# Head weights transposed behind the up-projection, first exponents and spreads sooner, in a nine-layer tower on one core

## The diff under test

TensorE's transposes of the head weights go from before the shifts of the later layer's biases to behind the up-projection (`f0_mm`), into banks 5 and 0 instead of 6 and 7. ScalarE's copies of them move behind the two gelu evictions, and the load of the exponent's table moves ahead of them. The wait for the 18 copies moves from ahead of the gather to ahead of the eight-head attention. `every_token(7, f0_b2)` moves ahead of the fillers, 13 fillers become 10, one filler is dropped, and later fillers write bank 4. In the eight-head attention ScalarE takes the first exponent ahead of the values' first two evictions; VectorE spreads heads 0 and 1 right after the first normalization, and heads 2 and 3 ahead of the second.

```diff
--- before.py
+++ after.py
@@ -513,10 +513,18 @@
             evac(att0[:, :, :], tiles(4, P), "s0_mm", 1, "sig_ready", ACT.Sigmoid)
             table_for(ACT.Gelu_apprx_tanh)
 
+            centre(hs[1], "x2")
+            evac(xt[1][0:D, :], bank[2][0:D, :], "x2_tr", 1, "x2t_ready")
+            for c in range(2):
+                evac(ht[:, 0, c, :], bank[3 + c][:, :], "f0_mm", c + 1, "f0_ready", ACT.Gelu_apprx_tanh,
+                     bias=cols128[:, c:c + 1])
+
+
+            table_for(ACT.Exp)
             act.wait_ge(sem("heads_tr"), 1)
             act.wait_ge(*nth("pads_zeroed"))
             hv = lambda ap: ap.rearrange("p (h d) -> p h d", h=HEADS4)
-            tr = lambda i: bank[6][0:D, i * D:(i + 1) * D].rearrange("p (h d) -> p h d", d=HD)
+            tr = lambda i: bank[5][0:D, i * D:(i + 1) * D].rearrange("p (h d) -> p h d", d=HD)
             for slot, i in ((0, 0), (1, 0), (2, 1), (3, 2), (4, 3), (5, 4)):
                 act.activation(hv(wt[0:D, slot, :])[:, :, 0:HD], tr(i), ACT.Copy).then_inc(sem("heads_w"), 1)
 
@@ -527,25 +535,17 @@
                 .then_inc(sem("heads_w"), 1)
             for rep in range(2):
                 two = lambda ap: ap.rearrange("p (k r d) -> p k r d", k=2, r=2)[:, :, rep, :]
-                k3, v3 = (bank[6][0:D, i * D:i * D + 32].rearrange("p (k d) -> p k d", k=2) for i in (5, 6))
+                k3, v3 = (bank[5][0:D, i * D:i * D + 32].rearrange("p (k d) -> p k d", k=2) for i in (5, 6))
                 act.activation(two(wt[0:D, 7, :])[:, :, 0:HD], k3, ACT.Copy).then_inc(sem("heads_w"), 1)
                 act.activation(two(wt[0:D, 8, :])[:, :, 0:half], k3[:, :, half:HD], ACT.Copy, scale=-1.0)\
                     .then_inc(sem("heads_w"), 1)
                 act.activation(two(wt[0:D, 8, :])[:, :, half:HD], k3[:, :, 0:half], ACT.Copy)\
                     .then_inc(sem("heads_w"), 1)
                 act.activation(two(wt_v3[0:D, :])[:, :, 0:HD], v3, ACT.Copy).then_inc(sem("heads_w"), 1)
-            act.activation(router_t[0:D, :], bank[6][0:D, 7 * D:7 * D + NE], ACT.Copy).then_inc(sem("heads_w"), 1)
-            act.activation(wo_t[:, :, :], bank[7][:, 0:2 * D].rearrange("p (i o) -> p i o", i=2), ACT.Copy)\
+            act.activation(router_t[0:D, :], bank[5][0:D, 7 * D:7 * D + NE], ACT.Copy).then_inc(sem("heads_w"), 1)
+            act.activation(wo_t[:, :, :], bank[0][:, 0:2 * D].rearrange("p (i o) -> p i o", i=2), ACT.Copy)\
                 .then_inc(sem("heads_w"), 1)
 
-            centre(hs[1], "x2")
-            evac(xt[1][0:D, :], bank[2][0:D, :], "x2_tr", 1, "x2t_ready")
-            for c in range(2):
-                evac(ht[:, 0, c, :], bank[3 + c][:, :], "f0_mm", c + 1, "f0_ready", ACT.Gelu_apprx_tanh,
-                     bias=cols128[:, c:c + 1])
-
-
-            table_for(ACT.Exp)
             centre(hs[2], "x3")
             evac(x3_twice[:, :], bank[2][:, :], "x3_tr", 1, "x3t_ready")
             for c in range(4):
@@ -555,8 +555,9 @@
                     evac(kt1[:, c, :], bank[2 + c % 2][:, :], "k1_mm", c + 1, "k1_by_act", ACT.Identity,
                          bias=cols128[:, COL_K + c:COL_K + c + 1])
             for half in range(2):
-                for q in (2 * half, 2 * half + 1):
-                    evac(v1[:, q, :], bank[q][:, :], "v1_mm", q + 1, "v1_ready")
+                if half:
+                    for q in range(Q):
+                        evac(v1[:, q, :], bank[q][:, :], "v1_mm", q + 1, "v1_ready")
                 blocks = slice(16 * half, 16 * half + 16)
                 evac(cexp[:, blocks, :], comp[:, blocks, :], "a1_shifted", half + 1, "a1_exp", ACT.Exp,
                      scale=1.0 / 8.0)
@@ -909,14 +910,16 @@
             for h in (4, 5):
                 compact(h, 4 + h % 4, "s1")
             normalize(slice(0, 16), "a1", 1, zero_first=True)
+            for n in range(2):
+                spread(n, "a1")
             for h in (6, 7):
                 compact(h, 4 + h % 4, "s1")
             dve.wait_ge(sem("s1_comp"), 8)
             shift(slice(16, 32), "a1", strict_bias[:, :])
-            for n in range(2):
+            for n in range(2, 4):
                 spread(n, "a1")
             normalize(slice(16, 32), "a1", 2, zero_first=True)
-            for n in range(2, 8):
+            for n in range(4, 8):
                 spread(n, "a1")
 
             dve.wait_ge(sem("a1_down"), 1)
@@ -1265,18 +1268,11 @@
             last.then_inc(sem("a0_mm"), 1)
 
 
-            loaded("heads_in")
-            for i, r in enumerate((D, D, D, D, D, D // 2, D // 2, NE)):
-                pe.transpose(bank[6][0:D, i * D:i * D + r], wnat[0:r, i, :], ident[0:r, 0:r])
-            for i in range(2):
-                last = pe.transpose(bank[7][:, i * D:(i + 1) * D], wo_pad[:, i, :], ident[0:D, 0:D])
-            last.then_inc(sem("heads_tr"), 1)
-
-
             loaded("l1_in")
             pe.wait_ge(sem("cols_ready"), 1)
             shifts(range(0, 1))
-            stay_busy(0, 13)
+            every_token(7, f0_b2)
+            stay_busy(0, 10)
             to_features(xs[1], 2, "x2_ready", "x2_tr")
             stay_busy(0, 2)
             pe.wait_ge(*nth("x2t_ready"))
@@ -1286,12 +1282,15 @@
             for c in range(2):
                 pe.matmul(bank[3 + c][:, :], f0_w1[:, c * P:(c + 1) * P], xt[1][:, :], start=True, stop=True)\
                     .then_inc(sem("f0_mm"), 1)
-            pe.wait_ge(sem("heads_w"), 18)
             pe.wait_ge(sem("wr_spread"), 1)
             pe.matmul(bank[6][:, 0:Q * SEQ], same_tok[:, :], small[:, 0, 0:Q * SEQ], start=True, stop=True)\
                 .then_inc(sem("wr_gather_mm"), 1)
-            every_token(7, f0_b2)
-            stay_busy(0, 1)
+            loaded("heads_in")
+            for i, r in enumerate((D, D, D, D, D, D // 2, D // 2, NE)):
+                pe.transpose(bank[5][0:D, i * D:i * D + r], wnat[0:r, i, :], ident[0:r, 0:r])
+            for i in range(2):
+                last = pe.transpose(bank[0][:, i * D:(i + 1) * D], wo_pad[:, i, :], ident[0:D, 0:D])
+            last.then_inc(sem("heads_tr"), 1)
             for c in range(2):
                 pe.wait_ge(sem("f0_ready"), c + 1)
                 for q in range(Q):
@@ -1301,12 +1300,13 @@
 
 
             shifts(range(1, NE // 2)).then_inc(sem("f1_shift_mm"), 1)
-            stay_busy(0, 11)
+            stay_busy(4, 11)
             for q in range(Q):
                 pe.wait_ge(*tile_of("x3_ready", q))
                 last = pe.transpose(bank[2][:, tok(q)], ln3_twice[:, q, :], ident[:, :])
             last.then_inc(sem("x3_tr"), 1)
-            stay_busy(0, 2)
+            stay_busy(4, 2)
+            pe.wait_ge(sem("heads_w"), 18)
             pe.wait_ge(sem("f1_bias_ready"), 1)
             pe.wait_ge(*nth("x3t_ready"))
             pe.wait_ge(sem("masks_b"), 2)
```

## The computation

```python
h = h + _L0_attn_ref(_layernorm(h, axis=-1), L0_attn_q_weight)          # sigmoid attention; h1
h = h + _L0_ffn_ref(_layernorm(h, axis=-1), ...)                        # x2 = layernorm(h1); h2
h = h + _L1_attn_ref(_layernorm(h, axis=-1), ...)                       # x3 = layernorm(h2); h3

def _L0_ffn_ref(x, attention_mask, wr, br, w1, b1, w2, b2):
    weights = (jnp.einsum('bsd,do->bso', x, wr) + br)[..., 0]
    _, idx = jax.lax.top_k(weights, k)                                  # 3 of an image's 8 tokens are kept
    h = jax.nn.gelu(jnp.einsum('bkd,dh->bkh', sel, w1) + b1)            # up-projection, 64 to 256
    y = jnp.einsum('bkh,hd->bkd', h, w2) + b2
    y = y * w_sel[..., None]
    return processed + x

def _L1_attn_ref(x, Wq, bq, Wk, bk, Wv, bv, Wu, bu):                    # 8 heads of 64
    scores = jnp.einsum('bihe,bjhe->bhij', q, k) / jnp.sqrt(jnp.asarray(e, jnp.float32))
    att = jax.nn.softmax(scores, axis=-1)                               # within an image, masked
    out = jnp.einsum('bhij,bjhe->bihe', att, v).reshape(b, t, h * e)
    return out @ Wu + bu

def _L2_attn_ref(inputs, ...): q = split_heads(x @ Wq.T + bq) ...       # Wq, Wk, Wv, Wpos, Wo transposed
def _L3_ffn_ref(x, ...): q = (h @ wq.T) ...                             # wq, wk, wv, wo, router_w transposed
```

## Where the time went without the edit

| what | number |
|---|---|
| time, median of 3 | 310.55 us |
| profiled execution: time / span | 311.13 us / 309.5 us |
| PE busy | 288.0 us (93%) |
| DVE busy | 135.0 us (44%) |
| ACT busy | 106.1 us (34%) |
| granted clock, slices 4 to 7 (31 to 62 us) | 8, 6, 9, 9 tenths |
| granted clock, slice 9 (70 to 77 us) | 5 tenths |
| chain that ended last, by engine | PE 65%, DVE 17%, SPq 10% |

### One profiled run, no edit

How to read it: one execution, slowest core, us unless ns; L and a number is a source line. 1 busy time by engine, 2 the same in 40 slices (tenths; PEclk the granted TensorE clock), 3 DMA queues, 4 the chain that set the end, 5 groups by cost and what they waited for, 6 DMA issues and landing times.

```text
span 309.5 us, 4115 instructions
## 1 busy us (share of the span) xinstructions
PE 288.0 (93%) x1552; PEld 165.9 (54%) x1552; DVE 135.0 (44%) x399; ACT 106.1 (34%) x219; POOL 31.8 (10%) x51
## 2 busy tenths in 40 slices
PE   5998599888999999999989999999999999999995
PEld 2563346446856885667544444444465547643422
DVE  6234315677152634481493111113171668536242
ACT  4363425353529552532461111111033010216600
POOL 8004101000022001000100000000042120010400
PEclk9999869995999997999999999999999999999999
DMA  8933199999000000000000000000000000000000
GB/s 145 166 88 83 21 203 154 155 152 126 2 0 0 2 1 2 0 0 2 0 0 2 0 0 0 0 0 2 1 1 0 2 0 0 2 0 0 0 2 18
DMA packets 31904, 10.31 MB, mean 33 GB/s; under 512 B 30443, under 2 KB 31566, under 8 KB 31886
## 3 DMA queue, kind: packets, MB, share of 16 engines
q1 hardware_dynamic: 31534, 9.59, 21.2%
q10 hardware_dynamic: 352, 0.48, 0.7%
HBM read 9.93 MB, written 0.13 MB: 33 GB/s over the span
## 4 chain that ended last, share of the span: by engine, by line
PE 65%; DVE 17%; SPq 10%; issue 3%; ACT 2%; POOL 2%; DMA 0%; DVEq 0%; ACTq 0%
PE bank L1559 18%; SPq L286 10%; PE bank L1194 5%; PE bank L1430 5%; PE bank L1668 3%; PE bank L1670 3%; PE bank L1440 3%; PE bank L1489 2%; PE bank L1550 2%; POOL rs L420 2%; PE bank L1508 2%; PE bank L1397 2%; DVE region_c L889 2%; PE bank L1375 1%; PE bank L1687 1%
## 5 line engine op out<-in xcount | busy, mean ns | idle before, releaser
L1194 PE MATMUL bank<-other_b,ident_b 128*128 128x512 bf16 x289 | 75.2, 410 | 4.5 <-POOL other_b L400 3.3
L1559 PE MATMUL bank<-w2s,region_b 128*128 128x512 f32 (+1 forms) x120 | 54.0, 592 | 0.0
L1194 PEld LDWEIGHTS bank<-other_b,ident_b 128*128 128x128 bf16 x289 | 29.3, 106 | 40.4 <-issue 11.7
L463 ACT ACTIVATE region_b<-bank 128x512 f32<-128x512 f32 (+4 forms) x45 | 24.7, 568 | 72.3 <-PE bank L1550 48.5
L1559 PEld LDWEIGHTS bank<-w2s,region_b 128*128 128x128 f32 x120 | 21.6, 190 | 21.5 <-issue 21.5
L420 POOL TENSOR_TENSOR rs<-var,half_neg 128x4 f32<-128x4 f32 x12 | 12.1, 1011 | 162.1 <-DVE var L734 123.7
L1053 DVE TENSOR_TENSOR region_b<-x,upath 128x512 f32<-128x512 f32 x17 | 11.7, 692 | 38.7 <-PE bank L1550 38.3
L469 ACT ACTIVATE xc<-h,mv 128x64 f32<-128x64 f32 x32 | 8.6, 347 | 25.0 <-DVE var L734 24.4
L463 ACT ACTIVATE region_a<-bank 128x512 f32<-128x512 f32 (+2 forms) x22 | 12.3, 601 | 10.5 <-DVE region_a L1024 2.9
L477 ACT ACT_TABLE_LOAD x10 | 12.8, 1283 | 1.6 <-PEq L1733 1.4
L1550 PEld LDWEIGHTS bank<-ident,region_b 128*128 128x128 f32 x68 | 8.2, 141 | 9.5 <-issue 7.4
(11 more groups left out here) (314 smaller groups left out, 405.0 us busy)
## 6 DMA issues: line engine op xcount, KB each, us to landing
w2s<-in_L_ffn_w2s_dram SPq DMA_DIRECT2D x2, 2032.0 KB, 24.2
region_a<-in_x_dram SPq DMA_DIRECT2D x4, 448.0 KB, 8.8
f_w<-in_L_ffn_W_dram SPq DMA_DIRECT2D x4, 256.0 KB, 6.6
w_nat<-in_L_ffn_w_dram SPq DMA_DIRECT2D x2, 256.0 KB
region_c<-in_L_tok_weight_dram ACTq DMA_DIRECT2D x1, 400.0 KB, 4.9
w2e_nat<-in_L_ffn_w_dram SPq DMA_DIRECT2D x1, 340.0 KB
padded<-in_L_attn_Wv_dram SPq DMA_DIRECT2D x2, 128.0 KB
w_end<-in_L_ffn_w_dram SPq DMA_DIRECT2D x2, 84.0 KB
```

Of the source, the lines that this page charges most:

```text
L463: return act.activation(dst, src, func, **kw).then_inc(sem(done), 1)
L1194: pe.matmul(bank[b][:, :], ident_b[:, :], bc(other_b[:, :], 1, 4), start=True, stop=True)
L1559: last = pe.matmul(bank[4 + q][:, :], z_t[:, s, tok(q)], weights, start=first, stop=final, skip_group_check=True)
```

## Forecast, written ahead of the run

It took the head weights' load to bind the stretch before the gated product, then VectorE's ranking. 310.55 - 8.4 - 1.4 gave about 300.8; with 0.7 taken back for the clock, 301.5 us, range 298.5 to 305.0.

## On the chip

New time over old: 0.9746, so faster.

The changed kernel takes 302.55 us (median of 4 runs, 301.68 to 302.97), the kernel before beside it 310.4 us (308.81 to 311.62): a ratio of 0.9746, 95% interval 0.9696 to 0.9797, about 7.9 us less. The profiled execution after took 301.68 us with a span of 300.0 us, the lowest of its runs; that of before (311.13, span 309.5) was near the top of its own, so the traces differ by 9.5 us and the medians by less.

A forecast was written before the change was run, and what follows sets the result against it.

The forecast's parts named there:

- x2 ready near 36.5: First feed-forward: with the load off the path and 10 full-clock fillers, x2 near 36.5, its transposes ended near 37.2, not 44.0.
- the gather's result near 39.5: First feed-forward: the up-projection follows x2's transposes at full clock, and its gather, late in the queue before, lands near 39.5.
- the larger term: First feed-forward: freed of the load, the gated product begins near 42.0 instead of 50.48; gain about 8.4 us.
- VectorE's ranking: First feed-forward: this 2.43 us of work binds next; moved transposes and 18 copies fit beside it, before centring near 44.2.
- the attention's new order: Eight-head attention: PE's first transposes start near 70.3 instead of 71.53, second pair without a gap; gain about 1.4 us.
- The way to slower: PE's new wait for x3, near 1.9 us, halves attention speed for over 20 us: 312 us; slower by over 0.5%: 0.02.
- The sum, 9.8 us: Whole kernel: the gains of 8.4 us before the gated product and 1.4 us in the eight-head attention, together.
- The 0.7 us that the prediction took back for the clock: Whole kernel: allowance for the clock, raising the forecast from about 300.8 to 301.5 us.

## Review

### Why the prediction was right, and where its terms were off

The main cause of the outcome is that TensorE no longer waits for the head weights' load before the first feed-forward. In the kernel before it stood idle for 3 us, until 36.01, and worked through 13 fillers at 0.43 us each, while the normalized features x2 were ready at 39.93 and could be transposed only from 43.56. The whole change with that wait alone put back took 305.74 us instead of 302.55, and x2's transposes started at 42.28 instead of 36.74 although x2 was ready at 36.30. The delay is 3.1 us from the later start (TensorE's next work at 35.79 against 32.69), plus 3.0 from half the clock (that work and the fillers took 6.5 us against 3.5), less the 0.55 us that TensorE otherwise waits for x2. The copies on ScalarE, which wait for the same load, had to move as well, as far as the traces show: with them in place and only four fillers, TensorE was free and x2 still came at 39.75. The wait gone with the copies left in place was not run. The second cause is the new order in the eight-head attention: alone it took 306.17 us where the kernel before took 309.84. The move of the weights alone took 304.74.

Point by point:

- The prediction had x2 ready near 36.5 and TensorE's transposes of it ended near 37.2. That was right: 36.39 and 37.38.
- It had the gather's result near 39.5, since the up-projection "follows at full clock" and the gather had stood "late in the queue before". This is the step that mis-sized the larger term. The kernel before already ran the up-projection at full clock (granted 1.00 from 44 us on, 1.82 us for the two matmuls in both traces), and its gather stood directly behind it, as it does after; the wait for the 18 copies between them had long been met (the last copy ended at 38.89). From the end of x2's transposes to VectorE's reading of the gather it was 3.72 us before (44.01 to 47.73) and 3.72 after (37.38 to 41.10), where the prediction had 2.3. So the gated product began at 43.95 instead of 42.0, and the term of 8.4 us measured 6.53 in the traces; the move alone gave 5.1 us in time.
- That VectorE's ranking would then end last, with the moved transposes beside it, was nearly right. The chain of waits runs through TensorE's down-projection, which began behind the transposes (0.85 us, in the place of 0.94 us of bias rows and a filler before) and ended at 43.86, 0.35 us behind VectorE's last work ahead of the product. ScalarE's 18 copies, done ahead of the next centring, cost nothing there, as forecast: ScalarE then waited 1.39 us for VectorE before that centring.
- For the attention's new order it forecast 1.4 us, "limited because PE is slow-clocked there". That was too small: 2.88 us in the traces and 3.4 by the timed ratio of this part alone. The clock was not a fixed property of that stretch. In the kernel before it fell where TensorE waited for the late spreads, to 0.50 between 72 and 76 us; with the spreads early it stayed at 1.00. The stretch from x3's transposes to the sum took 31.84 to 32.83 us in three traces with the old order and 28.80 to 28.96 in three with the new. With the old order and the gap filled with fillers, one execution kept the clock and was 1.6 us shorter in this stretch, leaving about 1.5 for the order, close to what was forecast. That the fall goes with the old order is shown in the traces; that the gap is what makes it fall is borne out by that one execution, while its timed runs (308.38 us, 305.87 to 311.82) leave it open.
- The way to slower that it named, a new wait of TensorE for the next features x3 (near 1.9 us) that drops the clock, did not come. TensorE waited 0.81 us for x3, as long as before: its own down-projection ended only at 43.86 us, so the forecast gap was mostly used up.
- The sum, 9.8 us, met 9.5 in the traces: one term 1.9 too large, the other 1.5 too small. That the two errors nearly cancelled was luck. The medians moved by 7.85, because the profiled execution of before was among its longer ones and that of after the shortest. The 0.7 us that the prediction took back for the clock kept its 301.5 us near the measured 302.55.

### What to carry to other kernels

A wait on TensorE for work that nothing needs soon can cost more than its own length: here 3 us of idle time became a delay of 5.5 us, since what followed ran at half the clock. Before an engine is charged for a late tile, its trace should be read with the wait put back alone: the transposes and copies that kept x2 back by 4 us (40.22 against 36.30) cost nothing while TensorE was later still. Where two engines are late behind one load, both have to be freed of it. A stretch out of which the change takes nothing that was waited for keeps its length: it should be read off the trace before, here the 3.72 us from x2's transposes to the gather. The time of a matmul should be read beside the granted clock of its own stretch and its own type: at 1.00 one of the up-projection's four passes (two for each matmul in the trace, in f32) took 0.46 us and a filler of the same width in bf16 0.23, at 0.50 the filler 0.43.

### What the runs showed of the hardware that was not expected

How long TensorE's clock stayed low differed widely. In the kernel before, behind the wait and thirteen fillers, it was back at 1.00 by 44 us. In the profiled execution of the kernel before with four fillers instead of thirteen, one of the longest of its ten, it stood at 0.50 from 36 us through the up-projection and the down-projection, and was back at 1.00 only near 60 us, behind the eleven fillers ahead of x3 (4.71 us). With nine fillers fewer the transposes of x2 started 3.5 us sooner (40.09 against 43.56), and those of x3 4.9 us later (59.76 against 54.87). What brought the clock back was not tried by itself.

Whether the clock falls at a given place differs between executions of the same code. Up to the eight-head attention the move of the weights alone and the whole change are the same program, and TensorE had the same short waits ahead of the up-projection in both profiled executions (0.55 and 0.25 us); the clock fell there in the one (1.82 us became 3.41) and not in the other. In both traces of the main comparison it also fell behind the experts of the later layer; the stretch of before, of after, and of the whole change with TensorE's wait put back, in which it did not fall:

```profile
118.00:125.00 7.00, 6.68 (x28) 2.94 (x26) 3.48 (x17) 1.66 (x8) 1.01 (x1) 0.76 0.00 0
```

```profile
109.00:116.00 7.00, 6.68 (x26) 2.90 (x26) 3.27 (x16) 1.65 (x8) 1.01 (x1) 0.77 0.00 0
```

```profile
114.00:121.00 7.00, 6.35 (x29) 2.90 (x29) 3.42 (x17) 1.83 (x9) 1.01 (x1) 1.00 0.00 0
```

From the attention's sum to the end the two traces with that fall took 222.70 and 222.79 us, and the attention's order alone, without it, 221.61 (82.69 to 304.3); the other four traces without it took 221.56 to 221.67. The fall costs 1.1 us. A single trace of a kernel whose clock can fall is therefore good to about a microsecond for each such place, and small terms have to be read from several.
